# A vision-transformer tower on eight cores: implied waits left out, bias first into PSUM, refitted orders, alternating column halves

## The chip, the cores and the metric

The kernel runs on the 8 cores of one Trainium2 chip. Each core takes 8 of the 64 images and all the weights; the cores exchange nothing. The time is the device time of the slowest core, in microseconds.

## The reference

For each image (3 x 96 x 96) the program computes one transformer layer on 37 tokens of 256 numbers:

```python
patches = ...                                   # 36 patches of 768 numbers each
z = layernorm(patches) * ln1_g + ln1_b
z = z @ W_proj + b_proj                         # 768 -> 256
z = layernorm(z) * ln2_g + ln2_b
h = concat([cls_token, z]) + pos_emb            # 37 tokens
n = layernorm(h)
Q, K, V = n @ Wq.T + bq, n @ Wk.T + bk, n @ Wv.T + bv    # 16 heads of 16
scores = Q K^T / 4 ; causal mask ; minus |i - j|
h = h + (softmax(scores) @ V) @ Wo.T + bo
n = layernorm(h)
q_n = round(n / (rowmax|n| / 127)) ; q_w = round(rhs / (colmax|rhs| / 127))
h = h + (q_n @ q_w) * both scales
```

## The kernel before, in words

A core's 296 token rows are cut into three tiles of 2, 3 and 3 images (74, 111 and 111 rows); a row of zeros stands for each class token. The attention works on four pairs of images, called blocks 0 to 3. Every engine has an order written out by hand, one unit after another, and engines meet by semaphores. TensorE's order is the list `PE_ORDER`; each name stands for one unit.

Front. For tile t, `xt` (L722) transposes the rows in two parts of three chunks of 128 numbers, into two PSUM banks. ScalarE's `xt_evac` (L493, L498) copies part 0 to SBUF and scales it by ln1_g, VectorE's `xt_evac` (L968, L975) copies part 1. `proj0` and `proj1` (L742) then multiply three chunks each by `wraw`, which comes in three loads (`load_proj`, two chunks each). Tiles 1 and 2 (`DIRECT`) are normalised in SBUF before they are transposed (`normalise`, L984). Tile 0 is not: its mean and deviation are turned into two rows by `rows` (L766) and put in by `centre` (L772), with two more rows `sc` that come out of the same product; for these the bias goes in through `sel` (L740), a matmul with two output rows, before chunk 5. Tiles 1 and 2 get their bias by `bias` (L753), a matmul of height one of `is_patch` and `rowv`.

Behind the projection, for each tile: `moments`, `variance`, ScalarE's `log_variance` and `root_guess`, a Newton step on VectorE (`newton_error`, `newton`), `gain2` (L1010), `tokens` (L1018), the same again for the third norm, `norm3` (L1023).

Attention. `ht` (L790) transposes a tile, `k` and `q` (L801) and `v` (L813) multiply it. `score(b)` lays the mask down (L824) and adds 16 small products of 32 rows by 37 columns (L832). VectorE subtracts the row maximum, ScalarE takes the exponential (L540), `pt` (L843) transposes the result, and `pv` (L859) multiplies it with V. In `pv` the outer loop runs over the two images `a` of the block; image 0 writes PSUM partitions 0 to 36, image 1 partitions 64 to 100. In `v` the loops are image `a`, half `e` of the output partitions, chunk `k`. Then `ot` (L871) transposes and `wo` (L881) multiplies. `fq` (L782, L784) turns the quantised weights, `qt` (L889) and `ff` (L901) make the last product, `finish` (L1115) the result.

An fp32 matmul is two records in the profile, as is its weight load; a transpose is one.

`bank` waits for whoever last used a PSUM bank and issues `FILL` filler matmuls (L711). `until` puts a wait on an engine ahead of the next instruction, `joined` puts it on the instruction itself; both leave out a wait that the same engine has had for the same semaphore. In `proj` the first chunk of a part waits for the whole part:

```python
if k == part * HALF:
    joined(mm, s_xg[t][part], HALF)
```

Of the kernel before, what the change touches and what calls it, by code (L numbers as in the profile page):

```python
# [8 lines left out]
ACT = mybir.ActivationFunctionType  # L9
# [10 lines left out]
P = 128  # L20
# [41 lines left out]

def counted(b, part):

    return sum(2 if i in IN_HALVES else 1 for i in range(b)) + (1 + (part or 0) if b in IN_HALVES else 1)
# [10 lines left out]
def build_program():  # L76
# [31 lines left out]
    rowv = sb("rowv", [1, D])  # L108
    is_patch = sb("is_patch", [1, MAXR])
# [4 lines left out]
    sel = sb("sel", [1, 2])  # L114
# [15 lines left out]
    squares = sb("squares", [P, D])  # L130
# [63 lines left out]
    s_sel, s_wsum, s_wmean, s_woc = sem("s_sel"), sem("s_wsum"), sem("s_wmean"), sem("s_woc")  # L194
# [14 lines left out]
    s_is_patch, s_proj_read, s_h, s_hb = sem("s_is_patch"), sem("s_proj_read"), sem("s_h"), sem("s_hb")  # L209
# [12 lines left out]
    def imgs(t):  # L222
# [5 lines left out]
    PE_ORDER = [("xt", 0), ("bias", 1), ("proj0", 0), ("proj1", 0), ("rows", 0), ("xt", 1), ("centre", 0),  # L228
# [6 lines left out]


    FILL = {('xt', 0): 11, ('ff', 0): 2}
# [27 lines left out]
    def waits_of(engine):  # L265


        reached = {}

        def new(sem_, value):  # L270
            if reached.get(sem_.name, 0) >= value:
# [11 lines left out]
        return until, joined  # L283

    with es, nc.Block() as block:
# [29 lines left out]
        def _(pool):  # L315
            done = [0]

            until, joined = waits_of(pool)
# [84 lines left out]
            def position_rows():  # L403
# [5 lines left out]
            pool.memset(is_patch[:], 1.0).then_inc(s_is_patch, 1)  # L409
            joined(pool.memset(is_patch[:, 0:max(ROWS)].rearrange("p (i n) -> p i n", n=TOKENS)[:, :, 0], 0.0),  # L410
                   s_is_patch, 1).then_inc(s_is_patch, 1)
# [9 lines left out]
            until(s_const, 16)  # L421
# [8 lines left out]
        def _(act):  # L430
# [4 lines left out]
            act.dma_start(rowv[:], row_vecs).then_inc(s_rowv, 16)  # L435
            act.preload_act_table_set("natural_log_exp_and_others")

            until, joined = waits_of(act)
            log_at = {}

            def square_sum(t):

                r = ROWS[t]
                joined(act.activation(squares[0:r, :], dev[0:r, t, :], ACT.Square, accum_out=ssq[0:r, t:t + 1]),
# [149 lines left out]
            log_variance(1, 0)  # L594
            log_variance(1, 1)
            root_guess(1, 0)
            root_guess(1, 1)
            sc_evac()
            musig_evac(0)
            xt_evac(1, 0)  # L600
            log_variance(1, 2)
            log_variance(2, 0)
            root_guess(2, 0)
            root_guess(1, 2)
            xt_evac(2, 0)
            log_variance(2, 1)
            log_variance(3, 0)
            root_guess(2, 1)
# [3 lines left out]
            log_variance(2, 2)  # L612
            log_variance(3, 1)
            root_guess(3, 1)
            root_guess(2, 2)
# [8 lines left out]
            exponentials(0)  # L624
            ht_evac(2)
            v_evac(1)
# [6 lines left out]
            pt_evac(1)  # L633
            ot_evac(0)
            exponentials(2)
            v_evac(2)
            exponentials(3, 0)
            exponentials(3, 1)
            pt_evac_first(2)
            pt_evac(2)  # L640
            v_evac(3)
            ot_evac(1)
            pt_evac(3)
            pt_evac_first(3)
            ot_evac(2)
            square_sum(0)
            quantise(0)
            log_variance(4, 0)
            row_mean_of(0)
            ot_evac(3, 0)  # L650
            ot_evac(3, 1)
            fq_evac()
            root_guess(4, 0)
            square_sum(1)
            row_mean_of(1)
            log_variance(4, 1)
            qt_evac(0)
            square_sum(2)
            quantise(1)
# [8 lines left out]
        def _(pe):  # L668
            until, joined = waits_of(pe)

            def drained(key):

                kind, i, part = key
                if kind == "proj0":
                    until(s_proj_read, i + 1)
                elif kind == "xt":
                    until(s_xg[i][part], HALF)
                elif kind == "rows":
                    until(s_musig_t, i + 1)
                elif kind == "ht":  # L680
                    until(s_ht, i + 1)
                elif kind == "q":
                    until(s_q, DC * (i + 1))
                elif kind == "k":
                    until(s_k, 2 * DC * (i + 1))
                elif kind == "v":
                    until(s_v, 2 * (i + 1))
                elif kind == "pt":
                    until(s_pt[part], i + 1)
                elif kind == "wo":  # L690
                    until(s_dev, i + 1)
                    until(s_mean, i + 1)
                elif kind == "qt":
                    until(s_qt, i + 1)
                elif kind == "ff":
                    until(s_fo, i + 1)
                elif kind == "score":
                    until(s_sub, counted(i, 1))
                elif kind == "ot":
                    until(s_o, DC * i + (part + 1 if i in IN_HALVES else DC))  # L700
                elif kind == "pv":
                    until(s_on, counted(i, part))
                elif kind == "fq":
                    until(s_fq, 2)

            def bank(*key):
                for held in before[key]:
                    drained(held)
                if key[2] == 0:
                    for _ in range(FILL.get(key[0:2], 0)):  # L710
                        pe.matmul(ps[:, bank_of[key], :], warm[:, 0:P], warm[:], start=True, stop=True)  # L711
                return bank_of[key]

            def xt(t):

                bank("xt", t, 0)
                until(s_const, 16)
                for part in range(2):
                    k_bank = bank("xt", t, 1) if part else bank_of["xt", t, 0]
                    for j in range(HALF):  # L720
                        k = HALF * part + j
                        mm = pe.transpose(ps[:, k_bank, j * P:j * P + ROWS[t]], xr[t][0:ROWS[t], k * P:(k + 1) * P],  # L722
                                          ident[0:ROWS[t], 0:ROWS[t]])
                        if t in DIRECT:
                            joined(mm, s_xn[t], part + 1)
                        else:
# [575 lines left out]
```

## Time and profile before

| | us |
|---|---|
| three runs | 57.69, 57.86, 59.9 |
| median | 57.86 |
| the profiled execution | 58.45 |
| span of its slowest core (core 4) | 56.8 |
| spans of the other cores | 54.7 to 55.7 |

The profile shows the instructions of one execution on each core; the span runs from the first to the last, and the execution's own time has 1.65 us more around it. The page is that of the slowest core, core 4. Its busy times: TensorE 48.1 us, its weight loads 34.2, VectorE 34.5, ScalarE 33.0, GpSimd 25.7. Clock values are the TensorE clock granted: 1.00 is 2.4 GHz, 0.50 is 1.2 GHz.

### The profile page before, as it was taken

To read this page: it belongs to the slowest core of one execution; us is meant where nothing else is said; L and a number is where in the kernel's file an instruction comes from. 1 tells how busy PE (TensorE), PEld (TensorE's weight loads), DVE (VectorE), ACT (ScalarE), POOL (GpSimd) and SP (SyncE) were. 2 spreads that over 40 slices of the span, in tenths; PEclk is the share of its full clock that TensorE was granted. 3 is DMA by queue.
4 is the path that set the end of the run, shared out by engine and by line. 5 is a ranking of instruction groups with operands and counts; after the bars stand their busy time and mean duration, and the time that the engine had idled before them with its cause. 6 is when DMAs were issued, how large, how long until landed. Compare 5 with 4: busy or idle time off the path is not lost.

```text
span 56.8 us, 1510 instructions; the slowest of 8 cores (54.7 to 56.8 us)
## 1 busy us (share of the span) xinstructions
PE 48.1 (85%) x536; PEld 34.2 (60%) x537; DVE 34.5 (61%) x113; ACT 33.0 (58%) x119; POOL 25.7 (45%) x60
## 2 busy tenths in 40 slices
PE   0799999997999799797799999999999999957200
PEld 0333653353768386685698799886989697714000
DVE  1106949469671999959486370691870493799910
ACT  0530080055600994497949979666679979899000
POOL 3998984007700004999998920000019950416000
PEclk9999999998559999999999999999999999999975
DMA  0399689999800000000000000000000000000232
GB/s 0 52 308 210 193 254 303 257 284 298 329 36 0 0 6 0 6 0 0 12 0 6 12 0 0 0 0 12 0 0 0 12 0 0 0 0 0 58 97 64
DMA packets 1849, 3.99 MB, mean 70 GB/s; under 512 B 225, under 2 KB 658, under 8 KB 1842
## 3 DMA queue, kind: packets, MB, share of 16 engines
q1 hardware_dynamic: 1696, 3.80, 23.7%
q10 hardware_dynamic: 146, 0.10, 0.6%
q8 instruction: 4, 0.07, 0.5%
q14 instruction: 3, 0.02, 0.1%
HBM read 3.59 MB, written 0.31 MB: 69 GB/s over the span
## 4 chain that ended last, share of the span: by engine, by line
PE 62%; DMA 12%; ACT 11%; SPq 3%; issue 3%; DVE 2%; DVEq 1%
PE ps L742 15%; DMA wraw<-w_proj 12%; PE ps L801 10%; PE ps L859 8%; PE ps L813 7%; PE ps L843 6%; ACT xg L493 4%; PE ps L881 3%; PE ps L832 3%; PE ps L824 2%; PE ps L871 2%; SPq L294 2%; SPq L290 1%; PE ps L722 1%; ACT qT L552 1%
## 5 line engine op out<-in xcount | busy, mean ns | idle before, releaser
L742 PE MATMUL ps<-wraw,xg 128*111 128x256 f32 (+1 forms) x36 | 10.9, 451 | 0.7 <-ACT xg L493 0.6
L742 PEld LDWEIGHTS ps<-wraw,xg 128*111 128x111 f32 (+1 forms) x36 | 6.7, 201 | 4.8 <-ACT xg L493 1.5
L711 PE MATMUL ps<-warm 128*128 128x512 bf16 x12 | 5.2, 606 | 1.8 <-POOL warm L407 1.7
L801 PE MATMUL ps<-hT,wa 128*128 128x111 f32 (+1 forms) x48 | 6.2, 278 | 0.4 <-ACT hT L514 0.4
L801 PEld LDWEIGHTS ps<-hT,wa 128*128 128x128 f32 x48 | 5.7, 191 | 0.8 <-ACT hT L514 0.5
L330 POOL TENSOR_SCALAR frnd<-ft,fscale 128x256 f32<-128x256 f32 x2 | 1.0, 483 | 9.3 <-DVE fscale L1129 9.3
L523 ACT ACTIVATE KK<-ps,bkm,consts_sb 128x111 f32<-128x111 f32 (+1 forms) x12 | 4.2, 431 | 1.1 <-PE ps L801 1.1
L1034 DVE TENSOR_REDUCE mx<-ps 101x16 f32<-101x592 f32 (+1 forms) x5 | 3.2, 647 | 2.7 <-PE ps L832 2.7
L859 PE MATMUL ps<-V,pT 128*37 128x34 f32 (+1 forms) x128 | 4.7, 204 | 0.0
L813 PE MATMUL ps<-wa,hT 128*64 128x128 f32 x64 | 4.6, 280 | 0.1
L859 PEld LDWEIGHTS ps<-V,pT 128*37 128x37 f32 (+1 forms) x128 | 4.3, 117 | 0.5
L493 ACT ACTIVATE xg<-ps,consts_sb 128x108 f32<-128x108 f32 x6 | 2.2, 439 | 3.5 <-PE ps L722 3.5
L711 PEld LDWEIGHTS ps<-warm 128*128 128x128 bf16 x13 | 1.6, 133 | 4.2 <-issue 4.2
L1055 DVE RECIPROCAL rden<-ps 101x16 f32<-101x16 f32 (+1 forms) x5 | 1.2, 233 | 4.6 <-PE ps L859 4.6
L813 PEld LDWEIGHTS ps<-wa,hT 128*64 128x64 f32 x64 | 3.7, 136 | 0.4 <-issue 0.2
L954 DVE TENSOR_SCALAR err<-guess,minus_half 111x1 f32<-111x1 f32 (+1 forms) x9 | 2.2, 269 | 2.6 <-ACT guess L484 2.6
L540 ACT ACTIVATE probs<-probs 101x592 f32<-101x592 f32 (+1 forms) x5 | 3.1, 620 | 0.8 <-DVE probs L1043 0.8
L843 PE MATMUL ps<-consts_sb,probs 101*128 101x101 f32 x32 | 3.6, 254 | 0.0
L939 DVE BATCH_NORM_STATS2 st<-xr 111x6 f32<-111x384 f32 (+1 forms) x6 | 3.0, 549 | 0.8 <-DMA xr<-x_rows 0.7
L351 POOL TENSOR_SCALAR wmean<-wsum 128x2 f32<-128x2 f32 x1 | 0.2, 244 | 6.7 <-ACT summed L590 6.7
L1043 DVE TENSOR_TENSOR probs<-ps,mx 101x592 f32<-101x592 f32 (+1 forms) x5 | 3.2, 638 | 0.1
L843 PEld LDWEIGHTS ps<-consts_sb,probs 101*128 101x128 f32 x32 | 2.9, 140 | 0.4 <-issue 0.2
(130 smaller groups left out, 107.9 us busy)
## 6 DMA issues: line engine op xcount, KB each, us to landing
wraw<-w_proj SPq DMA_DIRECT2D x3, 256.0 KB, 6.3
wa<-w_attn SPq DMA_DIRECT2D x1, 768.0 KB, 10.9
xr<-x_rows SPq DMA_DIRECT2D x2, 336.0 KB, 6.3
tokr<-token_rows SPq DMA_DIRECT2D x1, 448.0 KB, 9.2
wa<-w_attn SPq DMA_DIRECT2D x1, 256.0 KB, 10.8
ft<-ffn_t SPq DMA_DIRECT2D x1, 256.0 KB, 10.7
xr<-x_rows SPq DMA_DIRECT2D x1, 240.0 KB, 3.6
out<-res SPq DMA_DIRECT2D x2, 112.0 KB, 2.0
```

Of the source, the lines that this page charges most:

```text
L493: turned = act.activation(patches_of(xg[t][:, k, 0:ROWS[t]]), patches_of(ps[:, bank_of["xt", t, part], j * P:j * P + ROWS[t]]), ACT.Identi ...
L523: joined(act.activation(KK[:, c, imgs(t), e, :], ps[:, bank_of["k", t, 0], c * ROWS[t]:(c + 1) * ROWS[t]] .rearrange("p (i n) -> p i n", n ...
L540: joined(act.activation(e, e, ACT.Exp, scale=EXP_SCALE), s_sub, counted(b, part)).then_inc(s_exp, 1)
L711: pe.matmul(ps[:, bank_of[key], :], warm[:, 0:P], warm[:], start=True, stop=True)
L742: mm = pe.matmul(ps[0:PROJ_COLS[t], bank_of["proj0", t, 0], 0:D], xg[t][:, k, :], wraw[:, k, :], start=(k == 0 and t not in DIRECT), stop= ...
L801: mm = pe.matmul(ps[:, k_bank, c * ROWS[t]:(c + 1) * ROWS[t]], wa[:, which, k, c * P:(c + 1) * P], hT[:, k, imgs(t), 0:TOKENS], start=(k = ...
L813: mm = pe.matmul(ps[SLOT * e:SLOT * (e + 1), k_bank, a * P:(a + 1) * P], hT[:, k, 2 * b + a, :], wa[:, 2, k, e * P:(e + 1) * P], start=(k ...
L843: mm = pe.transpose(ps[:, k_bank, j * P:j * P + SPAN], probs[0:SPAN, b % 2, head:head + 2, :].rearrange("p e n -> p (e n)"), ident[0:SPAN, ...
L859: mm = pe.matmul(ps[rows, k_bank, pair * PAIR:(pair + 1) * PAIR], pT[:, b % 2, pair // HALF_PAIRS, pair % HALF_PAIRS, rows], V[:, 2 * b + ...
L939: stats_at[n, t] = mark(joined(dve.bn_stats(st1[0:r, t, k, :], part), s_xr[t], 16))
L1034: max_at[b, part] = mark(joined(dve.tensor_reduce(top, S, AX.X, ALU.max), s_score, b + 1))
L1043: settled(dve.tensor_tensor(probs[0:SPAN, b % 2, heads_of(part), 0:TOKENS] .rearrange("p (s m) n -> p s m n", s=n), S, top.unsqueeze(3).to ...
```

## The change

1. *Waits.* `waits_of` gets a set `COVERED` for each engine; a wait in it is not issued (18 on TensorE, 9 on VectorE, 11 on ScalarE, 3 on GpSimd). On TensorE, `ahead` collects the waits a unit needs, issues all but the last and puts the last on the unit's first matmul.
2. *Bias.* `sel` and `is_patch` are gone. `rowv` has 128 rows, of which all but the first are zero, and each tile has a `takes_bias` of 128 rows; one full-height matmul starts the group of every tile, tile 0's too. VectorE fills these tiles with memsets at the start, and ScalarE's load of `rowv` waits for the first.
3. *A chunk's wait.* A chunk of part 0, and of part 1 for tiles 1 and 2, waits for its own copy.
4. *Loops.* `v` runs `a, k, e` and `pv` runs `pair, a`, so that consecutive matmuls write different halves of the partitions.
5. *Orders.* All four engines' lists are rearranged. On TensorE `rows` goes ahead of `proj1` of tile 0, `score 1` ahead of `ht 2`, `score 3` ahead of `ot 0`, `pt 2` and `pt 3` ahead of `v 3` and `pv 2`, `wo 1` ahead of `ot 3`, `fq` behind it. One filler less before `ff 0`. GpSimd makes the mask operands first and clears hT, V, probs and res behind the position rows. The squares get a buffer for each tile.

```diff
+            def bias(t):
+                need = ahead((s_takes_bias, TILES), (s_rowv, 16))
+                with_wait(pe.matmul(ps[0:PROJ_COLS[t], bank_of["proj0", t, 0], 0:D], takes_bias[t][:], rowv[:], start=True,
+                                    stop=False), need)
...
                 for k in range(part * HALF, (part + 1) * HALF):
-                    if t == 0 and k == KC - 1:
-                        until(s_rowv, 16)
-                        pe.matmul(ps[SC:SC + 2, bank_of["proj0", 0, 0], 0:D], sel[:], rowv[:, 0:D], start=False,
-                                  stop=False, skip_group_check=True)._wait_ge(s_sel, 1)
+                    one_by_one = part == 0 or t in DIRECT
+                    chunk = (s_xg[t][part], k - part * HALF + 1 if one_by_one else HALF)
+                    needs = [(s_wproj[k // PIECE], 16), chunk]
...
             def v(b):
-                    for e in range(2):
-                        for k in range(DC):
+                    for k in range(DC):
+                        for e in range(2):
...
             def pv(b):
-                    for a in range(2):
-                        for pair in range(heads.start // 2, heads.stop // 2):
+                    for pair in range(heads.start // 2, heads.stop // 2):
+                        for a in range(2):
...
+        def ahead(*needs):
+            due = [need for need in needs if new(*need)]
+            for need in due[:-1]:
+                engine.wait_ge(*need)
+            return due[-1] if due else None
...
-    PE_ORDER = [("xt", 0), ("bias", 1), ("proj0", 0), ("proj1", 0), ("rows", 0), ("xt", 1), ("centre", 0),
+    PE_ORDER = [("xt", 0), ("bias", 0), ("bias", 1), ("proj0", 0), ("rows", 0), ("proj1", 0), ("xt", 1),
+                ("centre", 0), ("proj0", 1), ("proj1", 1), ("xt", 2), ("bias", 2), ("proj0", 2), ("proj1", 2),
+                ("ht", 0), ("k", 0), ("v", 0), ("q", 0), ("ht", 1), ("score", 0), ("k", 1), ("q", 1), ("v", 1),
+                ("score", 1), ("ht", 2), ("pt", 0), ("k", 2), ("q", 2), ("pv", 0), ("score", 2), ("pt", 1), ("v", 2),
+                ("score", 3), ("ot", 0), ("pv", 1), ("pt", 2), ("v", 3), ("pt", 3), ("pv", 2), ("ot", 1), ("wo", 0),
+                ("ot", 2), ("pv", 3), ("wo", 1), ("ot", 3), ("fq", 0), ("wo", 2), ("qt", 0), ("ff", 0), ("qt", 1),
+                ("qt", 2), ("ff", 1), ("ff", 2)]
...
-            clears()
+            mask_operands()
             patch_rows(0)
             position_rows()
-            mask_operands()
+            until(s_const, 16)
+            clears()
             centred_weights()
```

VectorE's order in the front, after (before, the Newton step of tile 1 came ahead of tile 0's copy and deviation, and `gain2(1)` behind `xt_evac(2, 1)`):

```python
moments(1, 0); variance(1, 0); moments(1, 1); variance(1, 1); patch_root(0); patch_error(0); xt_evac(0, 1)
patch_deviation(0); newton_error(1, 1); newton(1, 1); normalise(1, 0); normalise(1, 1); moments(1, 2)
variance(1, 2); xt_evac(1, 1); moments(2, 0); newton_error(1, 2); variance(2, 0); newton(1, 2); gain2(0)
normalise(2, 0); newton_error(2, 0); normalise(2, 1); newton(2, 0); moments(2, 1); tokens(0); variance(2, 1)
moments(3, 0); gain2(1); variance(3, 0); xt_evac(2, 1)
```

## Rows read from the trace of the kernel before

**Rows 1.** The cores: span and mean granted clock.

```profile
core 3: 55.7 us, clock 0.994
core 4: 56.8 us, clock 0.952
```

**Rows 2.** The page of core 4: busy times, clock slices, the chain's shares.

```profile
PE 48.1 (85%) x536; PEld 34.2 (60%) x537; DVE 34.5 (61%) x113; ACT 33.0 (58%) x119; POOL 25.7 (45%) x60
...
PEclk9999999998559999999999999999999999999975
...
PE 62%; DMA 12%; ACT 11%; SPq 3%; issue 3%; DVE 2%; DVEq 1%
```

**Rows 3.** The chain that ended last on core 4: start, length, what.

```profile
2.89 7.07 DMA wraw<-w_proj
...
10.01 0.67 PE ps L742 x2
10.68 0.52 PE ps L740 x2
...
12.03 0.45 PE ps L722 x3
...
12.50 1.12 ACT xg L493 x3
...
13.66 4.53 PE ps L742 x12
18.19 0.30 PE ps L722 x3
...
18.52 1.12 ACT xg L493 x3
...
19.68 2.84 PE ps L742 x12
```

**Rows 4.** The chain on core 6, the same unit as at 13.66.

```profile
13.71 2.84 PE ps L742 x12
```

**Rows 5.** The chain on core 4, one unit each of V, L859 and score.

```profile
24.23 1.12 PE ps L813 x16
...
34.80 1.15 PE ps L859 x32
...
36.18 0.42 PE ps L832 x32
```

**Rows 6.** L859 on core 4 by slices: window, length, matmul busy (records), loads, clock.

```profile
34.90:35.10 0.20, 0.20 (x10) 0.20 (x9) 1.00 0.00 0
...
35.30:35.50 0.20, 0.20 (x15) 0.20 (x11) 1.00 0.00 0
```

**Rows 7.** The timeline of core 4 around the exponential of pair 1.

```profile
35.74 0.73 ACT L540 ACTIVATE probs<-probs 101x592 f32<-101x592 f32 x1
...
36.53 0.91 PE L843 MATMUL ps<-consts_sb,probs 101*128 101x101 f32 x8
```

**Rows 8.** The timeline of core 6, VectorE and TensorE around tile 2.

```profile
15.90 0.86 DVE L984 TENSOR_SCALAR xr<-xr,mv,rstd 111x384 f32<-111x384 f32 x2
16.42 0.89 PE L722 MATMUL ps<-consts_sb,xr 111*128 111x111 f32 x6
...
18.07 0.65 DVE L968 TENSOR_SCALAR xg<-ps,consts_sb 128x108 f32<-128x108 f32 x2
18.12 0.69 PE L742 MATMUL ps<-wraw,xg 128*111 128x256 f32 x2 [0.20 <-ACT xg L493]
```

**Rows 9.** The timeline of core 4, GpSimd: clears, position rows, idle time.

```profile
2.17 0.95 POOL L384 MEMSET hT<- 128x1024 f32 x1
...
7.31 0.75 POOL L389 MEMSET res<- 128x768 f32 x1
...
13.10 0.72 POOL L404 TENSOR_TENSOR pos<-tokr 112x256 f32<-112x256 f32 x1 [3.79 <-DMA tokr<-token_rows]
...
22.03 0.24 POOL L351 TENSOR_SCALAR wmean<-wsum 128x2 f32<-128x2 f32 x1 [6.68 <-ACT summed L590]
```

More of the change, by code:

```diff
@@ L668, in _ @@
         def _(pe):
-            until, joined = waits_of(pe)
+            until, joined, ahead = waits_of(pe, COVERED["PE"])
             def drained(key):
@@ L674, in drained @@
                 if kind == "proj0":
[L675 to L712, printed above, removed]
+                    return [(s_proj_read, i + 1)]
+                if kind == "xt":
+                    return [(s_xg[i][part], HALF)]
+                if kind == "rows":
+                    return [(s_musig_t, i + 1)]
@@ new lines, in drained @@
+                if kind == "ht":
+                    return [(s_ht, i + 1)]
+                if kind == "q":
+                    return [(s_q, DC * (i + 1))]
+                if kind == "k":
+                    return [(s_k, 2 * DC * (i + 1))]
+                if kind == "v":
+                    return [(s_v, 2 * (i + 1))]
+                if kind == "pt":
+                    return [(s_pt[part], i + 1)]
+                if kind == "wo":
+                    return [(s_dev, i + 1), (s_mean, i + 1)]
@@ new lines, in drained, with with_wait @@
+                if kind == "qt":
+                    return [(s_qt, i + 1)]
+                if kind == "ff":
+                    return [(s_fo, i + 1)]
+                if kind == "score":
+                    return [(s_sub, counted(i, 1))]
+                if kind == "ot":
+                    return [(s_o, DC * i + (part + 1 if i in IN_HALVES else DC))]
+                if kind == "pv":
+                    return [(s_on, counted(i, part))]
+                return [(s_fq, 2)]
+            def with_wait(ins, need):
+                return ins._wait_ge(*need) if need else ins
@@ new lines, in bank @@
+            def bank(key, *needs):
+                drains = [need for held in before[key] for need in drained(held)]
+                fill = FILL.get(key[0:2], 0) if key[2] == 0 else 0
+                if fill:
+                    need = ahead(*drains)
+                    for _ in range(fill):
+                        with_wait(pe.matmul(ps[:, bank_of[key], :], warm[:, 0:P], warm[:], start=True, stop=True), need)
+                        need = None
+                    drains = []
+                return bank_of[key], ahead(*drains, *needs)
@@ L748, in proj @@
                 if part == 1:
                     mm.then_inc(s_proj[t] if t in DIRECT else s_proj_const, 1)
-            def bias(t):
-                until(s_rowv, 16)
-                joined(pe.matmul(ps[0:ROWS[t], bank_of["proj0", t, 0], 0:D], is_patch[:, 0:ROWS[t]], rowv[:, 0:D],
-                                 start=True, stop=False), s_is_patch, 2)
             def proj0(t):
@@ L820, in score @@
                 t = TILE_OF_IMG[2 * b + 1]
[L821 removed]
+                _, need = bank(("score", b, 0), (s_masks, 6))
                 for s in range(GROUPS):
                     half = slice(SLOT * (s % 2), SLOT * (s % 2) + TOKENS)
[L824 to L827 removed]
+                    with_wait(pe.matmul(ps[:, SCORE + s, 0:DC * BT], rep[half, :],
+                                        decayb[half, :].unsqueeze(1).to_broadcast([TOKENS, 2 * DC, TOKENS]),
+                                        start=True, stop=True), need)
+                    need = None
+                need = ahead((s_k, 2 * DC * (t + 1)), (s_q, DC * (t + 1)))
                 for c in range(DC):
@@ new lines, in pv @@
+                    for pair in range(heads.start // 2, heads.stop // 2):
+                        if pair % HALF_PAIRS == 0:
+                            need = need or ahead((s_pt[pair // HALF_PAIRS], b + 1))
+                        for a in range(2):
+                            rows = slice(SLOT, SPAN) if a else slice(0, TOKENS if k_bank == OUT_BANK else SLOT)
+                            mm = with_wait(pe.matmul(ps[rows, k_bank, pair * PAIR:(pair + 1) * PAIR],
+                                                     pT[:, b % 2, pair // HALF_PAIRS, pair % HALF_PAIRS, rows],
+                                                     V[:, 2 * b + a, pair, :, :].rearrange("p e d -> p (e d)"), start=True,
+                                                     stop=True, skip_group_check=True), need)
+                            need = None
```

297 lines of the change are left out of this document (142 added, 155 removed), and 6 rows, old and new, of the table PE_ORDER.

## The prediction

> **What bounds the kernel now.** I first compared the cores. The slowest, core 4, spans 56.8 us; the next, core 3, spans 55.7 [rows 1]. The clock row of core 4 has two slices at half speed, at about 14 to 17 us [rows 2]. The twelve matmul records of the projection took 4.53 us there, against 2.84 us on core 6 [rows 3, 4]: 1.2 GHz against 2.4 GHz, a loss of 1.7 us that belongs to that execution of that core. The profiled execution took 58.45 us, 1.65 more than its span; the median of the three runs is 57.86. I make the sum against 58.45 and carry its ratio over to 57.86.
>
> Next I read the chain that ended last. From 2.89 us it waits 7.07 us for the last third of the projection's weights, so until 9.96. From there on TensorE holds it, 62% of the span [rows 2], with two waits for ScalarE of 1.12 us each, in which half of a transposed tile is scaled out of PSUM [rows 3]. TensorE is busy 85% of the time [rows 2]. After the last output projection comes a tail of short steps on three engines.
>
> So three places pay if they get shorter: TensorE's work between the last weight landing and tile 1, the two waits for ScalarE, and TensorE's own units in the attention. What runs on the other engines pays only where TensorE waits for it.
>
> **Part 1, bias and norm rows of tile 0.** After the last weights land, TensorE runs chunk 4 (0.67), the two-column bias matmul L740 (0.52), chunk 5 and the two-row transpose L766, and only at 12.03 the transposes of tile 1: 2.06 us in all [rows 3]. In the new order the bias is added before the first chunk and the norm rows come between the two halves, so two chunks remain. A chunk is two of the twelve records that take 2.84 us [rows 4], so 0.47; two are 0.95, and with 0.1 for the start 1.05. Saved: 1.0 us.
>
> The work that left this place lands at 7 to 9.5 us. There are now two full-height bias matmuls of 256 columns (a chunk each, 0.95 together) where one of height one stood, and they lie where TensorE waits for the second and third part of the weights. I cost them at nothing; without that cover they would cost about what L740 cost, 0.5 us. The norm rows now need tile 0's deviation before chunk 3, and VectorE's new order makes it ahead of tile 1's Newton step; so tile 1 is normalised later, by my count at 10.3 and 10.7 us, still before the transposes want it at 11.1.
>
> The bias row is now loaded through a ScalarE queue that first waits for one memset on VectorE. That memset is the first thing on an engine with nothing else to do. Bounds 0 and 0.3 us on the landing, which is not what the first chunk waits for last; I take 0.
>
> **Part 2, a wait for each chunk.** The product of a half used to wait for all three chunks that ScalarE scales; now each chunk waits for its own. ScalarE takes 1.12/3 = 0.37 us a chunk and TensorE 0.47, so after the first chunk TensorE never catches up. Tile 1: from first transpose (12.03) to first product (13.66) it was 1.63 us [rows 3]. Now TensorE has six transposes (0.89 us in the array, of which the last 0.25 is pipeline that the next unit overlaps: 0.65 [rows 8]) and the centring matmul (like L740, 0.52) and 0.1 for starts: 1.3. Saved 0.35. Tile 2: from 18.19 to 19.68 was 1.49 us [rows 3]; now 0.65 + 0.47 for the full-height bias + 0.1 = 1.2. Saved 0.3. Together that is less than the two waits, since most of each lay beside other TensorE work.
>
> What is late next? VectorE. On core 6 it normalises tile 2's halves from 15.90 to 16.76, and TensorE begins their transposes at 16.42; its scaled copies of the second half begin at 18.07, TensorE's product at 18.12 [rows 8]. Those copies now have tile 1's gain, an operation of some 0.45 us, ahead of them. Followed through VectorE's queue, the second half of tile 2 is normalised 0.1 to 0.2 us after TensorE wants it and the copies come in time by 0.2 us. That keeps this part between 0.2 and 0.8; I take 0.65. Parts 1 and 2: 1.65 us.
>
> **Part 3, alternating column halves.** For the product of probabilities and V (L859) the images of a pair are now issued in turn; their outputs lie in different halves of the partitions. 32 records of 34 columns take 1.15 us, 36 ns each; the score's 32 records of 74 columns, spread over many parts of the array, take 0.42, so 13 ns each [rows 5]. Within a unit of L859, 10 records run in a slice of 0.2 us while one half is worked through, and 15 in the middle, where the first half ends and the second begins [rows 6]: there the halves run side by side. So alternated, a unit should take 16 x 36 ns + 0.1 = 0.70 us. Four units: 1.8 us. For V (L813) the bounds are -0.1 and 0.4 us a unit. Its groups of four already change halves, and 16 records of 128 columns take 1.12 us, 70 ns each [rows 5], where 256 columns take 237: already faster than one after the other. I take 0.
>
> The Trainium skill (TensorE: Matmul & The Clock Gate, Part 3) says that a weight load overlaps matmuls in flight only when the row group differs, and both halves here use all rows. By that rule each load would still wait, the 1.8 would be 0 and the whole rival (a). The middle of the unit [rows 6] speaks against it.
>
> Not all of the 1.8 arrives. ScalarE copies K and Q of tile 2 and then takes the exponential of pair 1, which ends at 36.47; TensorE's transposes of it start at 36.53 [rows 7]. A first unit that is 0.45 us faster only makes TensorE wait there. Past it I followed the queues in the new order: pair 3's scores come earlier, which gives VectorE and ScalarE room once, and ScalarE is again the later one before the third and fourth L859. I count 0.9 of the 1.8 at the end of the last output projection; bounds 0 and 1.8.
>
> **Part 4, the rest.** Waits left out: one that is implied costs only its issue, and the chain holds such pieces of a few hundredths; 0.1 us in all, bounds 0 and 0.5. One filler fewer ahead of the first feed-forward: hidden behind ScalarE, 0. GpSimd's clears move behind the position rows. They ran from 2.17 to 8.06, 5.9 us; now they start at about 13.8 and end near 19.8. The first reader of a cleared tile is ScalarE's copy of hT, at over 19 us, whose clear comes first, and GpSimd stood idle for 6.7 us up to 22.03 [rows 9]. Nothing, unless the clears slow VectorE (bound 0 to 0.3). One buffer for the squares of each tile: 0.
>
> **Sum:** 58.45 - (1.0 + 0.65 + 0.9 + 0.1) = 55.8 us. Ratio 0.955; times 57.86: **55.2 us**.
>
> **Rivals.** (a) *Alternation gives nothing*: Parts 1, 2 and 4 are left, 1.75 us, so 56.7 and, carried over, 56.1. For it: records of one half are 36 ns apart for 34 columns, so something other than streaming may set the pace. Against: rows 6. (b) *VectorE becomes the bound of the front* and ScalarE keeps the rest: only Part 1 and 0.1 arrive, 58.45 - 1.1, carried over 56.8. For it: normalisation of tile 2 already comes just as TensorE wants it [rows 8]. (c) *Slower than before*: each change of half empties the array. Place: 15 changes in a unit of L859 instead of 1 (3 in the last), 7 instead of 3 in one of V, 70 more in all. The rest brings 1.75, so from 0.025 us a change the kernel is slower, from 0.042 by over 2%. At 0.1 us (L740's 0.52 is about half streaming, with two changes of kind) it would be 56.7 + 7.0, carried over 63.1. Against: V changes halves already and its 70 ns leave no room for it. (d) *The clock*: without a half-speed stretch on the slowest core, core 3's 55.7 would be the start, 1.1 less: 54.1. With one more on that core, 1.7 more: 56.9. The rows show only that it fell once, behind a stretch in which TensorE waited for loads and for ScalarE.
>
> **Chances.** Forecast 0.60 (own range 54.5 to 56.0); (a) 0.15; (b) 0.10; (c) 0.03; (d) faster 0.06, slower 0.06. The range for 8 in 10 takes in (a), (b) and both of (d): 54.1 to 57.0. A measurement of this kernel tells about 2% from no change, so the borders are 56.7 and 59.0. Faster by over 2%: forecast, (a), the faster (d), 0.81. Within 2%: (b) and most of the slower (d), 0.15. Slower: (c) and a worse clock, 0.04.
>
> **What would show it.** Right: tile 1's transposes start within 1.1 us of the last weights' landing, and its first product 1.3 us later; a unit of L859 takes 0.6 to 0.8 us and one of V still 1.1; TensorE waits 0.3 to 0.5 us before the transposes of pair 1, released by the exponential; the last output projection ends some 2.5 us earlier. Wrong: L859 still at 1.15 us (a) or above (c); TensorE waiting for VectorE's normalisation or copies between 14 and 18 us (b); half-speed slices on more cores, or none (d).

## Result and profile after

Over 20 runs of each, the changed kernel takes 57.41 us in the median (56.17 to 58.17), the kernel before 58.26 (57.55 to 62.53), a quotient of 0.985. Every ratio from here on compares only fast runs, in which no die fell behind, so it isn't the quotient of the medians printed beside it: here 56.3 us, from 3 of the 20 runs, against 57.86, which gives 0.973, interval 0.967 to 0.980.

The 56.3 us lie in the wide range of 54.1 to 57.0, but not in the 54.5 to 56.0 of the forecast's own mechanism. The wide range had that room for rivals (a), (b) and (d), and none of them came as written, so that the time lies in it is in part luck. The forecast itself was 55.2, a ratio of 0.955: of some 2.6 us only some 1.5 came. The interval excludes 0.955, so the gap is not noise.

The cores first, as in [rows 1]. The profiled execution took 57.46 us.

```profile
core 1: 55.9 us, clock 0.939
core 5: 54.0 us, clock 0.988
```

The page of core 1, the slowest, against [rows 2]:

```profile
PE 45.0 (80%) x536; PEld 32.6 (58%) x536; DVE 37.3 (67%) x120; ACT 33.6 (60%) x119; POOL 25.7 (46%) x58
...
PEclk9999999999999557999999999999999999999755
...
PE 47%; ACT 14%; DMA 14%; DVE 13%; SPq 4%; issue 2%; DVEq 1%
...
L992 DVE TENSOR_SCALAR xr<-xr,mv,rstd 111x384 f32<-111x384 f32 x4 | 4.1, 1045 | 0.0
```

TensorE lost 3.1 us of busy time, and its share of the chain fell from 62% to 47%. VectorE is busy for 2.8 us more and now holds 13% of the chain. The last line holds most of that: the four normalisations of tiles 1 and 2, 1045 ns each on the mean, where the two of tile 2 in [rows 8] took 0.86 us together, some 0.47 each.

The chain on core 1 (start, length, what):

```profile
14.38 2.69 DVE xr L992
...
18.74 4.16 PE ps L762 x12
```

The chain on core 5, at full clock:

```profile
14.53 1.98 DVE xr L992
...
18.07 2.65 PE ps L762 x12
...
32.16 1.45 ACT KK L537 x4
33.61 0.49 ACT Q L573 x2
34.10 0.61 ACT probs L554
...
34.75 0.92 PE ps L854 x8
35.67 1.02 PE ps L823 x16
...
37.67 0.70 PE ps L870 x32
```

Where [rows 3] had two waits for ScalarE's scaled chunks, tile 2 now waits for VectorE's normalisation. Its product takes 2.65 us on this core, as in [rows 4], and 4.16 on core 1. Against [rows 5], V (L823) takes 1.02 instead of 1.12 and the product with V (L870) 0.70 instead of 1.15. Ahead of pair 1's transposes (L854) the chain lies on ScalarE for 2.55 us, up to the end of the exponential, as the forecast had it against [rows 7]. The timeline of core 5 shows what stands beside the normalisation, in answer to [rows 8, 9]:

```profile
13.50 0.95 POOL L400 MEMSET hT<- 128x1024 f32 x1
...
14.39 1.91 POOL L401 MEMSET V<- 128x2176 f32 x1
...
14.45 2.06 DVE L992 TENSOR_SCALAR xr<-xr,mv,rstd 111x384 f32<-111x384 f32 x1
...
16.36 0.31 POOL L402 MEMSET V<- 64x64 f32 x1
...
16.57 1.07 PE L741 MATMUL ps<-consts_sb,xr 111*128 111x111 f32 x6 [1.46 <-DVE xr L992]
...
16.61 0.47 DVE L992 TENSOR_SCALAR xr<-xr,mv,rstd 111x384 f32<-111x384 f32 x1
...
34.15 0.49 PE L843 MATMUL ps<-KK,Q 32*37 32x74 f32 x32 [0.20 <-ACT Q L573]
```

The first half of tile 2 takes 2.06 us and ends just behind GpSimd's clear of V; the second half, the same instruction, takes 0.47. TensorE stands still for 1.46 us before it can transpose, on core 1 for 2.1. Before, TensorE began these transposes while the second half was still being normalised [rows 8], and GpSimd's clears were over at 8.06 [rows 9]. The forecast had GpSimd's clears here at nothing.

Stretches of TensorE's work, read on all eight cores of the profiled executions, give the balance:

| us | before | after |
|---|---|---|
| start of tile 1's transposes (median) | 12.05 | 11.36 |
| transposes to first product, tile 1 / tile 2 | 1.70 / 1.70 | 1.24 / 1.34 |
| first product of tile 1 to first product of tile 2 | 4.41 | 5.41 to 5.87 |
| first product of tile 2 to TensorE's last record | 33.18 | 32.27 |

(The last two lines without core 4 before and core 1 after, whose clock fell in the stretch.) The third line gives back more than 1 us of what the others bring.

### The profile page after: what moved, and what is told of

The parts are those of the page before. It is cut to its first block, busy times and chain, and to the rows that moved or that the text cites. A ratio compares the mean times of both kernels' runs of the same rounds, so it can differ in the third digit from the quotient of the medians.

```text
span 55.9 us, 1475 instructions; the slowest of 8 cores (54.0 to 55.9 us)
## 1 busy us (share of the span) xinstructions
PE 45.0 (80%) x536; PEld 32.6 (58%) x536; DVE 37.3 (67%) x120; ACT 33.6 (60%) x119; POOL 25.7 (46%) x58
## 4 chain that ended last, share of the span: by engine, by line
PE 47%; ACT 14%; DMA 14%; DVE 13%; SPq 4%; issue 2%; DVEq 1%
DMA xr<-x_rows 14%; PE ps L811 9%; PE ps L762 7%; PE ps L823 7%; PE ps L854 6%; DVE xr L992 6%; PE ps L870 4%; PE ps L892 3%; ACT KK L537 3%; SPq L310 2%; PE ps L843 2%; DVE st L947 2%; ACT Q L573 2%; PE ps L882 2%; DVE xg L976 2%
## 5 line engine op out<-in xcount | busy, mean ns | idle before, releaser
L762 PE MATMUL ps<-wraw,xg 128*111 128x256 f32 (+1 forms) x36 | 10.5, 440 | 0.7 <-DMA wraw<-w_proj 0.6
L762 PEld LDWEIGHTS ps<-wraw,xg 128*111 128x111 f32 (+1 forms) x36 | 6.9, 201 | 3.9 <-issue 1.0
L729 PE MATMUL ps<-warm 128*128 128x512 bf16 x12 | 4.4, 525 | 1.7 <-POOL warm L423 1.7
L823 PE MATMUL ps<-wa,hT 128*64 128x128 f32 x64 | 4.4, 279 | 0.0
L992 DVE TENSOR_SCALAR xr<-xr,mv,rstd 111x384 f32<-111x384 f32 x4 | 4.1, 1045 | 0.0
L392 POOL TENSOR_SCALAR err<-guess,minus_half 74x1 f32<-74x1 f32 (+1 forms) x2 | 0.7, 336 | 7.3 <-ACT guess L498 7.3
L741 PE MATMUL ps<-consts_sb,xr 111*128 111x111 f32 (+1 forms) x18 | 2.3, 254 | 2.2 <-DVE xr L992 2.1
L854 PE MATMUL ps<-consts_sb,probs 101*128 101x101 f32 x32 | 3.8, 257 | 0.1
L823 PEld LDWEIGHTS ps<-wa,hT 128*64 128x64 f32 x64 | 3.4, 136 | 0.4
L741 PEld LDWEIGHTS ps<-consts_sb,xr 111*128 111x128 f32 (+1 forms) x18 | 1.8, 140 | 3.1 <-DVE xr L992 2.8
L547 ACT ACTIVATE V<-ps 64x256 f32<-64x256 f32 x8 | 3.1, 385 | 0.6 <-PE ps L823 0.5
L854 PEld LDWEIGHTS ps<-consts_sb,probs 101*128 101x128 f32 x32 | 2.9, 140 | 0.7 <-ACT probs L554 0.4
```

Of the source, the lines that this page charges most:

```text
L547: joined(act.activation(V[rows, 2 * b:2 * b + 2, :, e, 0:HD], ps[rows, bank_of["v", b, 0], 0:D] .rearrange("p (i a d) -> p i a d", i=2, d= ...
L729: with_wait(pe.matmul(ps[:, bank_of[key], :], warm[:, 0:P], warm[:], start=True, stop=True), need)
L741: mm = with_wait(pe.transpose(ps[:, k_bank, j * P:j * P + ROWS[t]], xr[t][0:ROWS[t], k * P:(k + 1) * P], ident[0:ROWS[t], 0:ROWS[t]]), need)
L762: mm = with_wait(pe.matmul(ps[0:PROJ_COLS[t], bank_of["proj0", t, 0], 0:D], xg[t][:, k, :], wraw[:, k, :], start=False, stop=(k == KC - 1) ...
L823: mm = with_wait(pe.matmul(ps[SLOT * e:SLOT * (e + 1), k_bank, a * P:(a + 1) * P], hT[:, k, 2 * b + a, :], wa[:, 2, k, e * P:(e + 1) * P], ...
L854: mm = with_wait(pe.transpose(ps[:, k_bank, j * P:j * P + SPAN], probs[0:SPAN, b % 2, head:head + 2, :].rearrange("p e n -> p (e n)"), ide ...
```

## Experiments

In kernels 2 and 4, and those built on 4, a line of the changed kernel stands some five lines further down (L762 is L767, L823 is L828, L870 is L875). The first four ask one question: is it the clears? Theory A says that VectorE's normalisation is held while GpSimd runs a memset, and that this is the loss. The rival says that VectorE's new queue alone brings the second tile late, rival (b) of the prediction. Runs 1 to 4 shared one set of runs of the kernel before (median 58.35), runs 5 to 8 another (58.03), runs 9 to 12 a third (58.55).

**1. Clears first again.** The changed kernel with GpSimd's old place for the clears; the wait for the masks, which had been left out in the new order, is issued again.

```diff
-            mask_operands()
+            clears()
             patch_rows(0)
             position_rows()
+            mask_operands()
             until(s_const, 16)
-            clears()
             centred_weights()
```

> The changed kernel with GpSimd's clears at the start again, as before the change (and TensorE's wait for the mask operands back, since they now come later). Theory A (GpSimd's large memset and VectorE's normalisation of tile 2 exclude each other): the normalisation, 2.0 to 2.7 us in the changed kernel, is back at 0.47 us; tile 2's transposes start at 15.1 to 15.4 us instead of 16.6 on a core that is not late with its loads; undisturbed cores span 52.6 to 53.0 us instead of 53.8 to 54.3; ratio to the kernel before 0.94 to 0.95. Rival B (the new order of VectorE alone is late): the normalisation still ends at about 16.4 us and the span stays at 54 us, ratio 0.97.

Measured: 54.8 us, ratio 0.941 (0.934 to 0.947), spans 52.5 to 53.1. VectorE's tile xr on core 0 (ns: least, median, most; first and last start):

```profile
L992 DVE TENSOR_SCALAR xr<-xr,mv,rstd x4: 468/472/479, 9.7 to 15.0; 111x384 f32<-111x384 f32 x4
```

In the changed kernel the same row on cores 5 and 1 reads:

```profile
L992 DVE TENSOR_SCALAR xr<-xr,mv,rstd x4: 466/478/2062, 9.6 to 16.6; 111x384 f32<-111x384 f32 x4
...
L992 DVE TENSOR_SCALAR xr<-xr,mv,rstd x4: 465/475/2764, 8.9 to 17.2; 111x384 f32<-111x384 f32 x4
```

With VectorE's order still the new one, no normalisation is longer than 0.48 us, on any core, and tile 2's transposes start at 15.0 to 15.7 us instead of 16.6 to 17.4. The rival is out.

**2. Clears late, but in small pieces.** If VectorE only waits for one instruction to end, pieces would let it in.

```diff
-                mark(pool.memset(V[:], 0.0))
+                for i in range(IMGS):
+                    piece = pool.memset(V[:, i], 0.0)
+                mark(piece)
```

and probs likewise in eight pieces. (The lines in between are left out.)

> The changed kernel with the clears where it has them, but V cleared by 8 memsets and probs by 8 instead of one each. If whoever comes first holds the shared access for a whole instruction, the normalisation waits for one piece at most: 0.5 to 0.8 us instead of 2.0, tile 2's transposes at 15.3 to 15.7 us, spans 52.8 to 53.3. If the two share a bandwidth for as long as the clears last, both halves of the normalisation are slow, 1 us or more each, and the span stays at 54 us.

Measured: 57.96 us, ratio 0.998 (0.993 to 1.002), spans 53.9 to 56.3. The timeline of core 0:

```profile
14.07 2.19 POOL L402 MEMSET V<- 128x272 f32 x8
...
14.36 2.11 DVE L997 TENSOR_SCALAR xr<-xr,mv,rstd 111x384 f32<-111x384 f32 x1
16.32 0.31 POOL L404 MEMSET V<- 64x64 f32 x1
...
16.57 0.47 DVE L997 TENSOR_SCALAR xr<-xr,mv,rstd 111x384 f32<-111x384 f32 x1
```

Neither expectation held. VectorE's instruction does not slip in between the pieces; it ends behind the eighth. The memset after it, 64x64, waits for the one before, and there the hold ends. It is so on all eight cores here and on all eight of the changed kernel: the normalisation ends 0.21 us after V's clear, or its last piece, and where it began during hT's clear it was held through both. So what counts is an unbroken row of memsets, not the length of one. That a pause of GpSimd is what lets VectorE in is my reading of this one place; no run put pauses between the pieces. From tile 1's product to tile 2's it is 5.65 to 6.51 us on the cores at full clock, against 5.41 to 5.87 in the changed kernel, so the pieces help nothing. Part of the gap between 0.998 and 0.973 is the clock: in each of the ten runs a core spans 56 us or more.

**3. Only the clears late, in the kernel before.**

```diff
-            clears()
+            mask_operands()
             patch_rows(0)
             position_rows()
-            mask_operands()
+            until(s_const, 16)
+            clears()
             centred_weights()
-            until(s_const, 16)
```

> The kernel before with one edit: mask operands first and the clears behind the position rows. Theory A: a normalisation of tile 2 (0.47 us before, started at 15.9) takes 1 to 2 us, because the clear of V runs from about 14.5 to 16.5; tile 2 and all behind it come 0.6 to 1.5 us later, ratio 1.01 to 1.03. Rival B: no difference, ratio 1.00.

Measured: 60.26 us (58.04 to 63.12), too scattered for an interval. The timeline of core 6:

```profile
14.79 1.91 POOL L385 MEMSET V<- 128x2176 f32 x1
...
15.64 1.65 DVE L984 TENSOR_SCALAR xr<-xr,mv,rstd 111x384 f32<-111x384 f32 x2
```

The two halves take 1.65 us instead of 0.86 [rows 8]. Here the normalisation begins 0.85 us into V's clear, on the other cores later still, so less is lost: the first half takes 0.58 to 1.27 us on six cores, and the usual 0.47 on cores 1 and 7, where less than 0.25 us of the clear is left. From tile 1's product to tile 2's it is 4.42 to 5.21 us at full clock, before 4.41; the spans, 55.0 to 56.4, are about 0.5 us longer. The expectation had 1 to 2 us for the instruction and is met on one core. The mechanism does not need the rest of the change; its price hangs on where the clears fall.

**4. Clears placed.** hT and V first, probs and res only when VectorE has normalised tile 1, ahead of the position rows.

```diff
+            def clears_late():
+
+                until(s_xn[1], 2)
...
+            clears()
+            until(s_clear, 3)
             mask_operands()
             patch_rows(0)
+            clears_late()
             position_rows()
-            until(s_const, 16)
-            clears()
```

> The changed kernel with hT and V cleared at the start, then the mask operands, and probs and res cleared only once tile 1 is normalised (a wait of GpSimd on that), ahead of the position rows: no long memset beside a VectorE step that reads and writes SBUF. Theory A: as the first run of this set or 0.1 to 0.3 us better, since the deviation of tile 0 isn't late either: undisturbed spans 52.4 to 52.9 us, ratio 0.935 to 0.95, and fewer cores with a stretch at half clock, since TensorE's wait of 1.5 to 2 us at 15 us is gone. Rival B: 54 us, ratio 0.97.

Measured: 54.59 us, ratio 0.937 (0.932 to 0.942), spans 52.1 to 52.3 on seven cores, 53.2 on the eighth. The timeline of core 6, in which GpSimd's row lies between VectorE's two pairs:

```profile
9.57 0.87 DVE L997 TENSOR_SCALAR xr<-xr,mv,rstd 111x384 f32<-111x384 f32 x2
...
10.56 1.81 POOL L408 MEMSET probs<- 128x2048 f32 x1 [2.30 <-DVE xr L997]
...
14.02 0.47 DVE L997 TENSOR_SCALAR xr<-xr,mv,rstd 111x384 f32<-111x384 f32 x1
```

First product of tile 1 to that of tile 2 is 3.69 to 4.12 us, the median 3.76; in run 1 it was 4.03. By time the two are not told apart (54.59 and 54.80 us, the intervals overlap). The other parts of the change are taken out of this kernel one by one. Its chain on core 6:

```profile
12.34 2.77 PE ps L767 x12
...
16.12 2.66 PE ps L767 x12
```

**5. L859's loops back**, on 4.

```diff
-                    for pair in range(heads.start // 2, heads.stop // 2):
-                        if pair % HALF_PAIRS == 0:
-                            need = need or ahead((s_pt[pair // HALF_PAIRS], b + 1))
-                        for a in range(2):
+                    for a in range(2):
+                        for pair in range(heads.start // 2, heads.stop // 2):
+                            if pair % HALF_PAIRS == 0:
+                                need = need or ahead((s_pt[pair // HALF_PAIRS], b + 1))
```

> The version with the clears placed (the fourth run, spans 52.1 to 52.3 us, ratio 0.937), with the loops of the product of probabilities and V back to image by image. Forecast's Part 3: a unit is 1.15 us instead of 0.70, but TensorE no longer waits for the exponential of pair 1, so only 0.9 of the 1.8 us is lost: undisturbed spans 53.0 to 53.2, ratio 0.952. Rival: all 1.8 us are lost, spans 53.9 to 54.1, ratio 0.967. Rival: ScalarE sets the pace throughout and nothing is lost, ratio 0.937.

The profiled execution took 142.78 us on this occasion, so its trace compares with nothing. Three timed runs gave 55.43, 56.25 and 55.71, ratio 0.973 (0.959 to 0.988). Inconclusive on where the time goes; it was run again as 9.

**6. One wait for three chunks**, on 4.

```diff
-                    one_by_one = part == 0 or t in DIRECT
+                    one_by_one = False
```

> The version with the clears placed, with one wait for a whole half before its first product instead of one a chunk. Forecast's Part 2: from the first transpose of tile 1 to its first product 1.65 us instead of 1.24, of tile 2 1.55 instead of 1.0 to 1.3; spans 0.65 to 0.9 us longer (52.9 to 53.1), ratio 0.95. Rival: VectorE's deliveries are the limit anyway and the span grows by less than 0.2.

Measured: 55.19 us, ratio 0.961 (0.949 to 0.973), spans 52.9 to 53.8. The chain of core 0:

```profile
12.46 1.11 ACT xg L512 x3
...
16.78 1.11 ACT xg L512 x3
```

The wait for three copies of ScalarE is on the chain for both tiles again, as in [rows 3]. Transposes to product are 1.76 and 1.65 us, tile to tile 4.33 instead of 3.76 (medians). Against kernel 4 that is 0.5 and 0.6 us more, of which the stretch behind tile 2's product gives 0.2 back (32.10 instead of 32.27). Part 2 is worth 0.8 to 1.0 us of span.

**7. All implied waits issued**, on 4.

```diff
-COVERED = {"PE": {("s_blank", 1), ("s_dev", 1), ...
+COVERED = {"PE": set(), "DVE": set(), "ACT": set(), "POOL": set()}
```

> The version with the clears placed, with none of the 41 implied waits left out. Forecast's Part 4: 0.1 us more, at most 0.5; spans 52.2 to 52.6, ratio 0.937 to 0.946. Rival (each wait drains its engine's queue for 0.05 us or more): 1 us or more, ratio over 0.955.

Measured: 54.83 us, ratio 0.957 (0.945 to 0.968), spans 52.1 to 53.2. By the ratio alone this is the rival (over 0.955), and the intervals of 4 and 7 don't meet. But they stand against different runs of the kernel before, and the medians of 4 and 7 differ by only 0.24 us. The trace decides: from the first product of tile 2 to TensorE's end 32.42 us against 32.27, and 0.03 more between tile 1's transposes and its product. That is 0.16 us for the waits, 0.2 with the front, and not 1.

**8. The two copies of tile 2's Q on VectorE**, on 4. The forecast had ScalarE as the limit ahead of pair 1.

```diff
             k_evac(2)
-            q_evac(2)
             exponentials(1)
...
             shifted(1)
+            q_evac(2)
             totals(0)
```

(The first part is ScalarE's order, the second VectorE's; the function that VectorE runs is left out.)

> The version with the clears placed, with the two copies of Q of tile 2 made by VectorE, which waits 2.2 us at that place, instead of ScalarE. If ScalarE's copies and exponential are what TensorE waits for ahead of pair 1 (Part 3), those transposes start 0.4 us earlier and the end comes 0.2 to 0.4 us earlier: spans 51.8 to 52.0, ratio 0.93. Rival: TensorE's wait only moves to a later pair and the end stays within 0.1 us.

Measured: 54.11 us, ratio 0.943 (0.934 to 0.952), spans 51.5 to 52.2. Tile 2's product to TensorE's end falls from 32.27 to 31.81. The chain of core 0:

```profile
31.31 0.70 PE ps L874 x32
32.01 0.24 PE ps L838 x4
32.25 0.42 PE ps L847 x32
32.67 0.84 PE ps L858 x8
```

TensorE now goes from the product with V (L874 here) through the scores into the transposes of pair 1 (L858) with nothing between; in the changed kernel 2.55 us of ScalarE stood on the chain there. The medians make it the fastest version, 54.11 against 54.59 and 54.79 for kernel 4; the ratio, taken against another set of runs, does not separate them.

**9. L859's loops back once more**, the edit of 5.

> The same kernel as the fifth run, whose profiled execution ran at less than half speed throughout and can't be read. As there: units of 1.15 us, the wait ahead of pair 1's transposes gone, undisturbed spans 53.0 to 53.2 us, 0.9 to 1.0 us over the version with the clears placed in the same job; rival 1.8 us over it.

Measured: 55.59 us, ratio 0.948 (0.938 to 0.959). The chain of core 0:

```profile
26.79 1.02 PE ps L828 x16
...
31.60 1.15 PE ps L875 x32
```

The unit is 1.15 us again, V stays at 1.02, and tile 2's product to TensorE's end is 33.27, 1.0 us longer. The spans are 53.3 to 54.4, above the expected 53.0 to 53.2: tile 2's product is late on most cores (4.22 us from tile to tile in the median, 3.76 in kernel 4). Of 4 x 0.45 = 1.8 us of TensorE's work, 1.0 reaches the end.

**10. Kernel 4 once more**, in the same set of runs as 9, 11 and 12.

> The version with the clears placed, once more, as the reference for this job: undisturbed spans 52.1 to 52.3 us, ratio 0.93 to 0.95 to the kernel before.

Measured: 54.79 us, ratio 0.941 (0.932 to 0.950); 32.24 to 32.31 from tile 2's product to the end. It repeats 4. The spans of the profiled execution (56.94 us) are 51.8 to 53.0, and 55.4 on core 3, where the last third of the weights landed at 12.3 us, elsewhere at 9.3 to 10.3.

**11. Only the loops, in the kernel before.**

```diff
-                    for e in range(2):
-                        for k in range(DC):
+                    for k in range(DC):
+                        for e in range(2):
...
-                    for a in range(2):
-                        for pair in range(heads.start // 2, heads.stop // 2):
+                    for pair in range(heads.start // 2, heads.stop // 2):
+                        for a in range(2):
```

> The kernel before with only the loops of V and of the product with V changed, all orders and waits as before. A unit of the latter takes 0.70 to 0.75 us. If the old order lets the gain through as the new one does, the stretch from the first product of tile 2 to TensorE's end falls from 33.18 to 32.3 us and the ratio is 0.984. If the old order, in which the transposes of pair 1 have 0.06 us of slack, gives it away at each pair, the stretch falls by under 0.4 us, ratio over 0.99.

Measured: 57.24 us, ratio 0.979 (0.969 to 0.988). The chain of core 0:

```profile
36.25 1.02 PE ps L813 x16
...
38.26 0.70 PE ps L859 x32
```

The same 0.70 and 1.02 in the old order. The stretch to TensorE's end falls by 0.68 us, between the two expectations: the alternation brings 0.7 of its own, and somewhat more with the new orders (1.0 in 9 and 0.14 in 12).

**12. V's loops back**, on 4.

```diff
-                    for k in range(DC):
-                        for e in range(2):
+                    for e in range(2):
+                        for k in range(DC):
```

> The version with the clears placed, with V's matmuls back in the order image, half, chunk. Forecast: alternation gives V nothing, a unit stays at 1.02 us (bounds 1.0 to 1.1) and the spans at 52.1 to 52.3. Rival: the unit is back at 1.11 us as in the kernel before, and the spans grow by 0.1 to 0.3 us.

Measured: 54.91 us, ratio 0.936 (0.925 to 0.946). The chain of core 0:

```profile
26.41 1.07 PE ps L828 x16
```

V is 1.07 instead of 1.02, the stretch 32.41 instead of about 32.27: between the forecast (1.02) and the rival (1.11). The alternation gives V 0.05 us a unit, which the time cannot resolve.

## Why the prediction was right and wrong

**Part 4 failed**, at the sentence "Nothing, unless the clears slow VectorE (bound 0 to 0.3)". I had asked who reads the cleared tiles and whether GpSimd was free, and not what VectorE does in those six microseconds. The clears delay tile 2's product by 5.64 - 3.76 = 1.9 us (medians of the changed kernel and of kernel 4, tile to tile), and with the clears elsewhere the ratio is 0.937 to 0.941 instead of 0.973. The evidence was in the trace of the kernel before, on a core I did not open. The timeline of core 5:

```profile
5.33 2.07 DVE L1139 TENSOR_SCALAR bkm<-consts_sb 128x2 f32<-128x2 f32 x2
...
5.57 1.81 POOL L388 MEMSET probs<- 128x2048 f32 x1
```

And that tile's group on the same core:

```profile
L1139 DVE TENSOR_SCALAR bkm<-consts_sb x2: 222/1082/1943, 5.3 to 5.5; 128x2 f32<-128x2 f32 x2
```

Two operations on two columns: one takes 222 ns, the other 1943, until the clear ends; on core 1 both are held. VectorE's next statistics of tile 0 queued behind them, up to 1.3 us late, but TensorE was waiting for weights then, and both cores span 55.1 us, like the median core: it cost nothing that shows. The Trainium skill (SBUF — State Buffer, Who interferes with whom) says that a tensor_scalar of VectorE in a two-port mode and an instruction of GpSimd exclude each other, for the whole instruction. The traces agree, with 2.06 to 2.76 us in place of 0.47, and run 2 shows the exclusion outlasting one instruction. Which mode the instruction ran in, no trace shows.

Rival (b), "VectorE becomes the bound of the front", named the right engine and place. Its reason, the queue, was wrong (run 1), and its price too: it left Part 2 and most of Part 3 at nothing, and both arrived.

**Part 1** (forecast 1.0). In kernel 4, tile 1's transposes start at 11.05 (median of 8 cores, before 12.05): 1.0. In the changed kernel's profiled execution 0.7. The cover I had named, work done while the weights are still landing, is missing on cores where the second third lands late. Core 6, timeline:

```profile
9.72 0.64 PE L762 MATMUL ps<-wraw,xg 128*98 128x256 f32 x2 [0.53 <-DMA wraw<-w_proj]
10.30 0.29 PE L776 MATMUL ps<-consts_sb,musig 74*2 74x74 f32 x2
10.52 1.54 PE L762 MATMUL ps<-wraw,xg 128*98 128x256 f32 x6
11.89 0.73 PE L741 MATMUL ps<-consts_sb,xr 111*128 111x111 f32 x6
```

There one chunk, the norm rows and three chunks stand behind a landing, not two chunks. The 0.3 us between the two kernels is when the loads land. In 15 of the 16 core executions of the two profiles the transposes start 0.99 us behind the landing of the last third, as forecast (before 1.99), or 2.30 us behind that of the second, whichever is later. The second lands at 9.4 to 9.8 us on three cores of the changed kernel, at 9.9 on one of kernel 4, and at 8.1 to 8.9 on the others. No run takes Part 1 back by itself; it is read from these traces.

**Part 2** (0.35 + 0.3 = 0.65). Measured 0.46 + 0.36 in the changed kernel; run 6 puts the part at 0.8 to 1.0. In kernel 4 the transposes of tile 2 reach the product in 1.01 us on four cores and in 1.08 in the median, less than my 1.2, so the part is 0.46 + 0.62 there. The term of 0.65 was too small. VectorE's copies come in time, as I had followed them.

**Part 3** (a unit at 0.70, 0.9 of 1.8 arriving, V at 0). The unit is 0.70 us in runs 4, 7, 11 and 12, forecast from [rows 5, 6]. TensorE waits for ScalarE ahead of pair 1's transposes: 0.20 us for Q, then 0.11 for the exponential, which ends at 34.71; together the 0.3 that was forecast, but two thirds of it at a wait that the forecast did not name. The stretch behind tile 2's first product shrank by 33.18 - 32.27 = 0.91 us, where 0.9 and 0.1 for the waits had been counted, and run 9 gives 1.0 for L859 alone. These do not simply add: runs 7, 9 and 12 take back 0.16, 1.0 and 0.14, together more than the 0.91, so the gains overlap or another part of the change gives some back behind tile 2; no run says which. No run takes the new orders back. Run 8 shows the limit: two copies moved off ScalarE free 0.46 us more. V gained 0.05 a unit. By the Trainium skill (TensorE: Matmul & The Clock Gate, Part 3) a weight load overlaps matmuls in flight only when the row group differs. The traces disagree: both halves use all 128 rows, and alternating them takes a unit from 1.15 us to 0.70. What sets the pace within one half, the load or the matmul, no run shows.

**The waits** (0.1): 0.16 in run 7. Rival (c) is out, since a change of half costs nothing that shows. Rival (a) is out by the unit's 0.70 us.

**The sum.** With the clears repaired the undisturbed cores span 52.2 us against 55.1, 2.9 against the forecast's 2.65. In the changed kernel 1.9 of it is lost to the clears and 0.3 to the landings, which leaves 0.7: the cores at full clock span 54.0 to 54.8. With that one step repaired the ratio is 0.94 instead of the forecast's 0.955: the other terms together were too small, and Part 2 is the one that was.

**The clock** (rival d). Of the core executions recorded, those with a mean clock under 0.955 were 26 of 232 before and 21 of 160 after, where such a core spans 55.5 to 56.6 us against a median of 54.2 of the others. In the kernels with the clears first or placed (1, 4 to 10, 12) there were 0 of 312 (8 of them in run 5's execution of 142.78 us, whose record says nothing); in 2, 3 and 11 27 of 152. The count is a low one: 8 more core executions of the changed kernel, at 0.962 to 0.965, span 55.6 to 56.3 us too. In 17 of its 20 runs such a core is the slowest, which puts the median of all 20 some 1.1 us above 56.3 us; whether the clears bring that about is not settled.

On core 1 the half-speed stretch (18.4 to 21.8 us) begins 1.3 us after the end of TensorE's 2.1 us wait, and tile 2's product takes 4.16 us instead of 2.65. That the wait brings the clock down fits the counts and isn't settled. In run 2, cores 2 and 5 fell after waits of 2.0 and 1.9 us, while cores 3 and 4 waited 2.3 and 2.2 us there and did not. In the kernel before, core 4 fell at 13.9 us behind a wait of 0.33 us that its seven other cores have as well, and run 6, where TensorE waits 0.45 and 0.48 us for ScalarE, did not fall. What decides stays open.

## What to carry to other kernels

Work moved to "where the engine is idle" has to be laid beside what its neighbour does at that time: for GpSimd's memsets, beside VectorE's tensor_scalar from SBUF to SBUF that something waits for. Look for one outlier in a group (least, median, most) on every core, even where it costs nothing; it is the price that the moved work will ask elsewhere. And when a unit on the bound gets shorter, follow the queue of the engine that is late next, since it decides how much arrives, as ScalarE did here with 1.0 of 1.8 us.

## What was unexpected of the hardware

The hold of VectorE spans a row of memsets, not one (2.19 us of eight pieces, 2.11 us for a 0.47 us instruction). It is not of everything: on core 5, the copies of tile 2's second half out of PSUM run beside GpSimd's memsets at their usual pace, three in 0.95 us, where two took 0.65 [rows 8].

```profile
17.29 1.81 POOL L404 MEMSET probs<- 128x2048 f32 x1
18.77 0.95 DVE L976 TENSOR_SCALAR xg<-ps,consts_sb 128x108 f32<-128x108 f32 x3
```

Nor is it of everything that stays in SBUF: the scalar_tensor_tensor L1026 (h from hg and pos, 74x256) lies beside the clear of probs on all eight cores and takes 457 to 465 ns; before, the same step took 468 on core 6 with GpSimd idle. The tensor_scalars of one column take their usual 0.20 to 0.25 us there.

GpSimd's arithmetic holds VectorE too, but for one instruction. The third norm of tiles 1 and 2 takes 677 and 830 ns on core 5 of the changed kernel:

```profile
L1031 DVE TENSOR_SCALAR hn<-h,mv,rstd x3: 401/677/830, 20.3 to 28.5; 111x256 f32<-111x256 f32 x2, 74x256 f32<-74x256 f32 x1
```

Each begins just behind the start of a row of GpSimd's (0.43 and 0.05 us) and ends 0.15 us after that row does, although GpSimd's next instruction had begun. On core 6 before they took 403 to 415 ns: GpSimd was at work there as well, but its row had only 0.1 and 0.2 us left.

And in TensorE the next matmul into the other half of the columns does not wait as one into the same half does, with the rows the same: 32 records take 0.70 us and not 1.15.
